# Loads and table transfers moved around the shared-expert stage of a two-layer gated transformer kernel

## The edit

The six shared-weight DMAs are issued in the norm phase. The store and reload of the selection tables move from the routing phase into the shared stage. In the first group, the selections begin at step 4, one per step, and three stand in each output tile (places 1, 4, 7) instead of two. The weight parts are split in another order (`w2` last). Loops of the stage become straight code with constant waits, and the credit block is dropped.

```diff
+        self.turned = sb("turned", [P, 5, 2, S], BF16)
+    def store(self, sync):
+        for q in range(5):
+            sync.dma_start(self.core.bounce[q].rearrange("h p m -> p h m"), self.turned[:, q]).then_inc(self.bounced, 16)
+    def load(self, sync):
+        sync.wait_ge(self.bounced, 16 * 5)
+        view = self.core.bounce.rearrange("q h (t e) m -> q e (h t) m", e=E0)
+        for part in range(3):
+            rows = slice(part * E0, (part + 1) * E0)
+            sync.dma_start(self.wT[rows].rearrange("e (t m) -> e t m", m=S), view[part]).then_inc(self.back, 16)
+            for k in range(2):
+                sync.dma_start(self.hotT[rows, k, :].rearrange("e (t m) -> e t m", m=S), view[3 + k]).then_inc(self.back, 16)
...
     def select(self, pe, n, u):
-        pe.wait_ge(self.ranked, CREDIT + number)
+        if number == 0:
+            pe.wait_ge(self.back, 16 * 9)
+        else:
+            pe.wait_ge(self.ranked, number)
...
-                        following.load(sync)
-                        sync.wait_ge(back, 16 * 9)
...
-        ph.credit()
+        SPLITS = [(n, s) for s in range(SHARED) for n in range(2)] + [(2, s) for s in range(SHARED)]
+        def ranks_up(n, j):
+            if n == 0:
+                return [j - NH // 2] if j >= NH // 2 else []
+            return [j]
+        def ranks_down(n, t):
+            per, first = (3, NH // 2) if n == 0 else (2, NH)
+            return [first + per * t + u for u in range(per)]
+            @block.sync
+            def _(sync):
+                ranking.store(sync)
+                ranking.load(sync)
...
-                with pe.Fori(0, B // Q // 2) as i:
-                    for q in range(2):
-                        n = 2 * i + q
+                for n in range(B // Q):
+                        for u in ranks_up(n, j):
+                            ranking.select(pe, n, u)
...
+                        places = (2, 6) if len(ranks) == 2 else (1, 4, 7)
...
-                        norm_phase(core, "norm_f0", (ins["L0_ffn_gate_w"], None, logits0))
-                        route_phase(core, 0, logits0[:], weights, slots, place, ranking=ranking, following=given)
+                        norm_phase(core, "norm_f0", (ins["L0_ffn_gate_w"], None, logits0), given)
+                        route_phase(core, 0, logits0[:], weights, slots, place, ranking=ranking)
```

More of the change, by code:

```diff
@@ L193, in __init__ @@
         self.temps = sb("temps", [S, 5, B])
+        self.turned = sb("turned", [P, 5, 2, S], BF16)
+        self.bounced, self.back = (core.nc.alloc_semaphore(f"ranking_{n}") for n in ("bounced", "back"))
+    def store(self, sync):
[9 more added lines that the diff above has]
+                sync.dma_start(self.hotT[rows, k, :].rearrange("e (t m) -> e t m", m=S), view[3 + k]).then_inc(self.back, 16)
     def use(self, ph, weights):
         self.ps, self.weights = ph.ps("psR", [P, 2, 512]), weights
-        self.selected, self.ranked, self.passed = ph.sem("selected"), ph.sem("ranked"), ph.sem("passed")
+        self.selected, self.ranked, self.passed = ph.plain("selected"), ph.plain("ranked"), ph.plain("passed")
     def which(self, n, u):
@@ L209, in select @@
             first = half * self.HALF + a * 400
-            last = self.nc.tensor.matmul(self.ps[0:S, a, 0:400], self.hotT[:, k, bass.ds(tile * S, S)],
+            last = self.nc.tensor.matmul(self.ps[0:S, a, 0:400], self.hotT[:, k, tile * S:(tile + 1) * S],
                                          self.wT[:, first:first + 400], start=True, stop=True)
@@ L215, in compare @@
         number, tile, k, half = self.which(n, u)
-        dve.wait_ge(self.selected, CREDIT + number + 1)
+        dve.wait_ge(self.selected, number + 1)
         self.nc.vector.scalar_tensor_tensor(
-            self.above[:].rearrange("p (a m) -> p a m", a=2), self.ps[0:S, :, 0:400], self.weights[:, k, bass.ds(tile, 1)],
-            self.before[:, bass.ds(N - tile * S + half * self.HALF, self.HALF)].rearrange("p (a m) -> p a m", a=2),
-            ALU.subtract, ALU.is_gt, accum_out=self.counts[:, half, k, bass.ds(tile, 1)]).then_inc(self.ranked, 1)
+            self.above[:].rearrange("p (a m) -> p a m", a=2), self.ps[0:S, :, 0:400], self.weights[:, k, tile:tile + 1],
+            self.before[:, N - tile * S + half * self.HALF:N - tile * S + (half + 1) * self.HALF].rearrange("p (a m) -> p a m", a=2),
+            ALU.subtract, ALU.is_gt, accum_out=self.counts[:, half, k, tile:tile + 1]).then_inc(self.ranked, 1)
     def place(self, v, step, slots, place):
@@ L1325, in slot_shape, with route_phase @@
     return (HALF0, 2 * E0) if layer == 0 else (P, NBLK1 * BLK1 // P)
-def route_phase(core, layer, logits, weights, slots, place, blocks=None, ranking=None, following=None):
+def route_phase(core, layer, logits, weights, slots, place, blocks=None, ranking=None):
     nc, ins = core.nc, core.ins
@@ L1346, in route_phase @@
             trash, before, wT, hotT, r1, r2 = ranking.trash, ranking.before, ranking.wT, ranking.hotT, ranking.r1[:], ranking.r2[:]
-            turned = ph.sb("turned", [P, 5, 2, S], BF16)
+            turned = ranking.turned
             rest = ph.sb("rest", [P, 2, S])
@@ L1351, in route_phase @@
             before_ready, rows_stored = ph.sem("before_ready"), ph.sem("rows_stored")
-            out_turned, bounced, back, blank = (ph.sem(n) for n in ("out_turned", "bounced", "back", "blank"))
+            out_turned, blank = (ph.sem(n) for n in ("out_turned", "blank"))
         else:
@@ L1588, in shared_phase @@
         ps1, ps3, psY = ([ph.ps(f"{n}{j}") for j in range(2)] for n in ("ps1", "ps3", "psY"))
-        w_high, w_low, x_split, both, silu, taken, hid_high, hidden, y_ready, y_taken = (ph.sem(n) for n in (
-            "w_high", "w_low", "x_split", "both", "silu", "taken", "hid_high", "hidden", "y_ready", "y_taken"))
+        w_high, w_low, x_high, x_low, both, silu, taken, hid_high, hidden, y_ready, y_taken = (ph.plain(n) for n in (
+            "w_high", "w_low", "x_high", "x_low", "both", "silu", "taken", "hid_high", "hidden", "y_ready", "y_taken"))
         ranking.use(ph, weights)
-        RANKS = ranking.STEPS // 2
-        assert RANKS == NH and RANKS == 2 * Q
-        RANK_AT = (2, 6)
-        ph.credit()
+        SPLITS = [(n, s) for s in range(SHARED) for n in range(2)] + [(2, s) for s in range(SHARED)]
[6 more added lines that the diff above has]
+            return [first + per * t + u for u in range(per)]
         with nc.Block() as block:
+            @block.sync
+            def _(sync):
+                ranking.store(sync)
+                ranking.load(sync)
             @block.gpsimd
@@ L1601, in _ @@
                     if n >= 2:
-                        pool.wait_ge(both, CREDIT + (n - 1) * NH)
+                        pool.wait_ge(both, (n - 1) * NH)
                     src = core.xnT[:, :, n * G:(n + 1) * G]
                     high, low = x[n % 2]
-                    pool.tensor_copy(high[:], src).then_inc(x_split, 1)
-                    pool.wait_ge(x_split, CREDIT + 2 * n + 1)
-                    pool.tensor_tensor(low[:], src, high[:].bitcast(F32), ALU.subtract).then_inc(x_split, 1)
+                    pool.tensor_copy(high[:], src).then_inc(x_high, 1)
@@ L1610, in _ @@
+                    pool.wait_ge(x_high, n + 1)
+                    pool.tensor_tensor(low[:], src, high[:].bitcast(F32), ALU.subtract).then_inc(x_low, 1)
             @block.tensor
             def _(pe):
-                with pe.Fori(0, B // Q // 2) as i:
-                    for q in range(2):
-                        n = 2 * i + q
-                        pe.wait_ge(x_split, CREDIT + 2 * n + 2)
+                for n in range(B // Q):
+                    pe.wait_ge(x_low, n + 1)
+                    for j in range(NH):
+                        s, f = divmod(j, FC)
+                        pe.wait_ge(w_low, 2 * s + 2)
+                        if n * NH + j > 1:
+                            pe.wait_ge(taken, n * NH + j - 1)
+                        for wj, ps in ((w[0], ps1), (w[1], ps3)):
+                            for k in range(KD):
+                                last = three_products(nc, ps[j % 2][:, 0:G], [part[:, s, k, f * P:(f + 1) * P] for part in wj],
+                                                      [part[:, k, :] for part in x[n % 2]], k == 0, k == KD - 1)
+                        last.then_inc(both, 1)
+                        for u in ranks_up(n, j):
+                            ranking.select(pe, n, u)
+                    pe.wait_ge(w_low, 3 * SHARED)
+                    for t in range(Q):
+                        ranks = ranks_down(n, t)
+                        places = (2, 6) if len(ranks) == 2 else (1, 4, 7)
+                        if n * Q + t > 1:
+                            pe.wait_ge(y_taken, n * Q + t - 1)
@@ L1616, in _ @@
                         for j in range(NH):
                             s, f = divmod(j, FC)
[L1618 to L1638, removed]
```

(32 more changed lines are left out.)

## What the kernel has to compute

```python
flat = layernorm(x).reshape(-1, 256)            # 1600 x 256
logits = flat @ gate_w                          # 16 experts
_, topi = top_k(softmax(logits) + gate_b, 2)
# per expert: keep the `capacity` tokens with the largest weight
vals, idx = top_k(where(assigned, w_tok, -inf), capacity)
y = (silu(flat[idx] @ w1) * (flat[idx] @ w3) @ w2) * vals
out = zeros.at[idxs].add(ys)
shared = mean over s of silu(flat @ sw1[s]) * (flat @ sw3[s]) @ sw2[s]
x = x + tanh(g_ffn[0]) * (out + shared)
```

## Where the time went without the edit

| what | value |
|---|---|
| median of 3 runs (lowest, highest) | 2091.57 us (2086.28, 2097.26) |
| profiled execution | 2090.06 us, span 2088.2 us |
| PE busy / DVE / ACT / POOL | 1634.7 / 1289.6 / 1019.8 / 907.6 us |
| mean granted TensorE clock | 0.898 of full speed |

### One profiled run, no edit

One profiled execution on the slowest core, in us unless ns is written; L12 is line 12 of the kernel. 1 busy time (PEld: TensorE's weight loads), 2 busy tenths in 40 slices (PEclk: granted clock), 3 DMA queues, 4 the chain that ended last, 5 costly groups with the idle time before them and its releaser, 6 DMA issues. The chain is left out here.

```text
span 2088.2 us, 44734 instructions
## 1 busy us (share of the span) xinstructions
PE 1634.7 (78%) x15006; PEld 1328.9 (64%) x15006; DVE 1289.6 (62%) x3146; ACT 1019.8 (49%) x2430; POOL 907.6 (43%) x900
## 2 busy tenths in 40 slices
PE   1899997369965886048999999999999537988940
PEld 1777775357755876036777777777777427888940
DVE  3577777556654664555566656666555447888855
ACT  1577775232204554046666666656665306666620
POOL 1555551110004452545456644565453106666634
PEclk9899999579978999569999999999999658999985
DMA  2100000120005663310000000000000015555622
GB/s 64 32 26 26 26 19 2 40 66 1 0 0 158 193 180 114 107 48 15 9 9 9 10 15 9 9 9 16 9 2 2 1 38 201 209 191 185 204 91 69
DMA packets 72525, 125.81 MB, mean 60 GB/s; under 512 B 16894, under 2 KB 52458, under 8 KB 67242
## 3 DMA queue, kind: packets, MB, share of 16 engines
q1 hardware_dynamic: 54890, 63.07, 9.9%
q0 software_dynamic: 17472, 60.60, 8.9%
HBM read 108.95 MB, written 14.64 MB: 59 GB/s over the span
## 5 line engine op out<-in xcount | busy, mean ns | idle before, releaser
L1159 DVE CUSTOM_DVE_ANT_0 L_xattn_wq<-attn_psS,attn_off 100x361 f32<-100x361 f32 x256 | 135.6, 530 | 222.6 <-PE attn_psS L1018 222.5
L1106 ACT ACTIVATE L_xattn_wo<-L_xattn_wq,attn_least 100x361 f32<-100x361 f32 x256 | 153.0, 598 | 135.1 <-DVE attn_least L1159 134.3
L1285 POOL TENSOR_TENSOR attn_rms<-attn_rms,minus_half 128x16 f32<-128x16 f32 (+1 forms) x64 | 186.6, 2915 | 5.3
L692 ACT ACTIVATE attn_probs<-attn_masked,attn_least 100x361 f32<-100x361 f32 x256 | 151.5, 594 | 22.8 <-DVE attn_least L739 14.9
L739 DVE CUSTOM_DVE_ANT_0 attn_masked<-attn_psS,attn_off 100x361 f32<-100x361 f32 x256 | 121.0, 525 | 14.4 <-PE attn_psS L593 14.4
L745 DVE COPY attn_probsT<-attn_psT 128x300 f32<-128x300 f32 x224 | 96.3, 465 | 54.0 <-PE attn_psT L603 54.0
L448 PE MATMUL experts_ps<-experts_xsT_high,experts_w_high 128*128 128x256 f32 x320 | 98.9, 309 | 35.6 <-ACT experts_whole L1883 24.9
L1024 PEld LDWEIGHTS attn_psT<-identity,L_xattn_wo 100*128 100x128 f32 (+1 forms) x768 | 80.8, 151 | 68.9 <-issue 65.7
L1915 DVE TENSOR_TENSOR experts_hid_low<-experts_whole,experts_hid_high 128x256 fp32r<-128x256 f32 (+1 forms) x224 | 96.5, 431 | 38.9 <-ACT experts_hid_high L1879 33.5
L1165 DVE COPY attn_probsT<-attn_psT 128x300 f32<-128x300 f32 x256 | 119.4, 466 | 1.3 <-PE attn_psT L1024 1.2
L1902 DVE TENSOR_TENSOR experts_w_low<-experts_w_raw,experts_w_high 128x2048 fp32r<-128x2048 f32 x40 | 91.6, 2297 | 41.4 <-ACT experts_w_high L1866 41.3
(11 more groups left out here) (360 smaller groups left out, 5559.7 us busy)
## 6 DMA issues: line engine op xcount, KB each, us to landing
experts_ew_raw<-in_L_ffn_ew_dram SPq DMA_DIRECT2D x48, 512.0 KB, 4.8
attn_ctx_raw<-in_ctx_dram SPq DMA_DIRECT2D x32, 361.0 KB, 3.0
results_dram<-experts_ys SPq DMA_DIRECT2D x20, 256.0 KB
results_dram<-experts_ys SPq DMA_DIRECT2D x16, 250.0 KB
rows_dram<-x_normed SPq DMA_DIRECT2D x2, 1600.0 KB
shared_w<-in_L_ffn_sw_dram SPq DMA_DIRECT2D x6, 512.0 KB, 6.4
x_tokens<-in_x_dram SPq DMA_DIRECT2D x1, 1600.0 KB
out_dram<-x_tokens SPq DMA_DIRECT2D x4, 400.0 KB
```

Source lines behind the costliest of these rows:

```text
L692: nc.scalar.activation(probs[:, i % 8, :], masked[:, i % 4, :], ACT.Exp, bias=least[:, q, h:h + 1], scale=-1.0, accum_out=total[:, q, h:h ...
L1106: nc.scalar.activation(probs[:, i % 4, :], masked[:, i % 2, :], ACT.Exp, bias=least[:, h:h + 1], scale=-1.0, accum_out=total[:, h:h + 1]). ...
L1159: nc.vector.tensor_tensor_reduce(masked[:, i % 2, :], psS[i % 2][0:S, 0:KEYS], off[:, b % 2, :], 1.0, 3e38, ALU.add, ALU.min, least[:, h:h ...
L1285: pool.tensor_tensor(rms[0:rows, t, :], rms[0:rows, t, :], core.half[0:rows, 0:HEADS], ALU.pow).then_inc(rms_ready, 1)
```

## On the chip

Change in run time: -0.58%.

| | before | after |
|---|---|---|
| median, all runs | 2092.56 us (2084.49 to 2097.26, 6 runs) | 2079.0 us (2076.57 to 2084.78, 6 runs) |
| ratio after / before, 95% interval | | 0.9942 (0.9921 to 0.9964) |
| profiled execution, span | 2090.06, 2088.2 us | 2077.11, 2075.3 us |
| mean granted TensorE clock | 0.898 | 0.903 |

A forecast was written before the change was run, and what follows sets the result against it. The prediction took the kernel, where the change acts, to be bound by a serial hand-over, then by TensorE. 18 + 8 - 4 = 22 us off 2091.57 gave 2070 us, range 2057 to 2081.

The forecast's parts named there:

- the hand-over: From routing's end to the shared stage's first product: both transfers leave this path, so the stage moves forward about 18 us.
- straight code: In the shared stage's loops: constant waits save 0.12 us at each selection, 8 us over 64.
- selections that chain: First group's output tiles: three selections each, 1.74 us from start to comparison end, stall about 1 us per tile, 4 in all.
- the 1.6 us of the forecast: After routing's last VectorE instruction at 410.39: a phase end and barrier, estimated at about 1.6 us, so splits start near 412.
- overlapping splits: Between first split and first product: GpSimd's and VectorE's splits now overlap, adding perhaps 0.5 to 1 us to 3.69.
- the 0.70 that the forecast read: Around one selection in the product stream, 544.09 to 544.79: 0.70 us, of which a selection costs near 0.6.
- The forecast way to end slower: First group: tables return late, selections all chain behind comparisons, unrolled code is fetched too slowly; 2104 us, slower given 0.03.

## Afterwards

### Why the prediction was right in its range and wrong in one term

The forecast was 22 us less (2070 us, range 2057 to 2081): 18 from the hand-over, 8 from straight code, 4 lost to selections that chain. Measured: 2079.0 us, 13.6 us less between medians, ratio 0.9942 (0.9921 to 0.9964). The direction and the main term were right; that the time still lies in the range, near its upper end, is owed to the width of the range, which took in the one term that failed.

**Main cause of the gain: the bounce of the selection tables through DRAM no longer holds the end of routing.** The bounce is the store of the tables to DRAM and their reload in another layout. From routing's last instruction to the first shared product it took 23.94 us before and 6.59 after, 17.35 us less; 18 was forecast. With the whole change in place, except that the weights were issued in routing rather than in the norm, the kernel took 2076.15 us (ratio to before 0.9929, 0.9906 to 0.9952), all of the gain. With the weights issued in the norm but the bounce left in routing it took 2085.42 us, 5.0 us less by its ratio (10.7 less to 0.4 more), for the stage still began 14 us after routing. The row of the first split had named the weight DMA as its releaser; that was the last wait of a chain, and the larger one stood before it. The new order of the weight splits was not run alone; in the trace after, all six low parts are done at 422.29 us (411.45 plus 10.84) and the fifth step, the first that either order could hold up, starts at 427.82, so no product waits for a part that the order moves.

**Inside the hand-over two sizes were off and nearly cancelled.** The phase end cost 0.76 us; the 1.6 us of the forecast was an estimate that no row had shown. From the first split (a split makes the high and the low part of a weight or token tile) to the first product, the forecast allowed 3.69 us plus 0.5 to 1 for overlapping splits; it took 5.83. VectorE's subtraction, about 1.15 us when it ran by itself (six in 6.90 us), took 2.82 us when GpSimd's subtraction was already running, and ended 1.08 us after it. The Trainium skill's page "SBUF — State Buffer", section "SBUF: two separate sides", says that GpSimd and a VectorE operation with two SBUF inputs share a port pair as an exclusive lock, and whichever starts second is blocked; this trace agrees: the end 1.08 us after GpSimd's, and 1.07 at a second such pair, fits a start at the other's end and not a slower run.

**The step that failed: straight code with constant waits was to save 0.12 us on each of 64 selections, 8 us.** A selection is a pair of small matmuls between the shared products; it fetches the weights that VectorE then compares. It saved about 1, under 0.02 us for each. With straight code alone the kernel took 2090.15 us for 2091.04 (ratio 0.9996, 0.9977 to 1.0015), and its shared stage 164.70 us for 165.70. Around a selection among the output products it is 0.67 or 0.68 us from product to product at most places with constant waits, and 0.67 to 0.71 with register waits; the 0.70 that the forecast read was one of the longer ones. A part of that gap was taken for register work without a row that showed it; the gap stays when the registers are gone. What makes it was not tested: the switch between product and selection matmuls, or the weight load that is not hidden behind a wait, are both open.

**The chained selections came as forecast, in a smaller size.** Three selections per output tile in the first group (the first four token tiles) follow each other every 1.75 us, the 1.74 that the forecast had read from selection start to comparison end, and TensorE waits for the comparison before: 0.36 to 0.44 us at four of them, not 1 us per tile, beside one longer wait at the start (1.27 us) that the kernel before has too (1.07). Group 1 lost 2.8 us in all, where the stalls alone had been put at 4: four selections fewer going up, four more and these waits going down, and 5 more products at the lower clock, 17 for 12. In the trace the placement is no plain loss: with the first group's selections placed as in the other groups TensorE waited 3.47 us for the tables, and the stage grew by 2.0 us. In the timed runs that is not seen: that kernel took 2076.33 us, no more than the change. The forecast way to end slower did not come about: the first selection of the change, 13.9 us after the first product, waited for no tables, and straight code alone made nothing slower.

**Sum.** 17.35 gained in the hand-over, 2.8 lost in group 1, 0.9 won in the other groups: 15.4 us at the inversion, counted from the end of routing. By the fourth fetch of token numbers in the routed experts 14.0 us are left, because the granted clock rose later there; at the end of the span 12.1 (12.9 less the 0.77 us by which this execution reached the end of routing sooner). Whether the late rise is the change's own doing is not shown: from the third to the fourth fetch the six profiled kernels (before, after, and four that make or undo a part of the change) took 11.8 to 13.3 us with no order by what they changed, and the products at 1.2 GHz at the start of the shared stage were between 8 and 23. The Trainium skill's page "TensorE: Matmul & The Clock Gate", section "What's actually happening", says that this count differs between runs of one kernel; the runs here, one profile of each kernel, show the spread but cannot part the kernel's share from chance.

### What to carry to other kernels

When a stage starts late, undo the waits in order: the wait that a row names is only the last one, and lifting it alone (the weights) exposed the one in front of it (the bounce). A transfer whose data is wanted only some products later belongs beside these products, not in front of a barrier; then see how long the first consumer can be put off before it costs (here 4 steps hid all of the 3.47 us, but the timed runs show no gain from it). A gap between matmuls that no wait explains is not yet loop or register work: look for the same gap in straight code before it is counted as a saving.

### What the runs showed of the hardware

- A GpSimd and a VectorE subtraction on SBUF data that overlapped behaved as if run one after the other: 2.82 us for the second against about 1.15 alone. The six weight subtractions took 10.84 us for 6.90, and 10.9 in the kernel with the weights early alone, where the two engines overlap too. With the two engines' work at the same moment, split to first product took 2.1 us longer.
- TensorE ran the first 12 products of the stage at 1.2 GHz before and 17 after, though it had been idle for 25.4 us before and 8.1 us after. In these two traces the shorter pause did not bring a sooner rise, and over the six there is no order by pause: 8 products after 10.2 us idle, 23 after 21.5.
